# A ViT tower block on one core: fewer warm-up products, a reordered token stage, and the last group's variances by TensorE

## The chip, the cores and the metric

The kernel runs on one core of one Trainium2 chip. The metric is device time in microseconds (us) of one execution, and the median over several runs is what is compared. A change of about 0.5% is what a measurement of this kernel can tell from none.

## The reference, cut to what matters

The input x has shape (8, 64, 128, 64): batch, channel, time, variable. Everything is float32.

```
patches of 16 steps with stride 8 along time (the last 8 steps padded with the edge value)
x_emb = concat(real, imag) of rfft(patch, norm="ortho"), over frequency and channel;  h = x_emb @ W.T   -> (8, 1024, 64)
h = layernorm(h + attention(h))      attention: 8 heads, no softmax, causal mask:
                                     sum over heads of (mask * (s Q_h) s^T) (E_h s^T)^T
h = layernorm(h + moe(h))            moe: gates w = softmax(mean over batch(h) @ Wr + br);
                                     8 experts of three layers with batch norm and relu, summed with w
layernorm(v) = (v - mean v) / sqrt(var v + 1e-5) over the 64 features, without scale and shift
```

The means are folded into the weights (a centring matrix and centred output weights), so that the kernel needs only variances: the mean of the squares over the 64 features, then root, reciprocal and product.

## The kernel before, in words

Batches are worked on in four pairs, the two of a pair in the lower and the upper 64 partitions. Features lie along partitions and tokens along columns. Five engines run their own instruction lists, written out by hand, and meet only at semaphores; there is no planner.

**Start.** SyncE loads the token weights `wg`, then x by pairs in four pieces each (L244 to L253). The pieces of pair 2 wait for the end of token unit 1, those of pair 3 for the end of unit 3, since they use the buffer again. TensorE runs `keep_clock(4, 256)` (L939): products of a tile of zeros, 128 rows by 256 columns, whose result nobody reads. Then it makes the 16 patch weights `a_w` from `wg` (L941 to L947), ScalarE and VectorE copy them out of PSUM (L382 to L387, L571 to L576), and TensorE runs `keep_clock(4, 256)` once more (L1205) before it waits for them.

**Token stage.** `tokens(u)` (L949) is 64 products of 64 by 256, which give 8 of the 16 patches of one pair. Six such units cover pairs 0, 1 and 3. TensorE issues unit 5 with `scores(0, 0)` between its halves (L967). Each unit's result is copied out of PSUM twice, once to its own rows and once to the other 64, so that both halves of the partitions hold it: ScalarE for batch j = 0 (L401), VectorE for j = 1 (L582), four copies of 64x256 each. ScalarE splits unit 5 around its copies of `queries(1, 0)` (L489, L495). Pair 2 is made another way: `both_patches`, `odd_patches` and `even_patches` (L988 to L1020) from differences that VectorE takes (`odd_differences` L678, `even_differences` L693), joined in `add_shared` (L701), whose rows GpSimd copies to the other half (L322 to L328). TensorE's order is tokens 0, 1, 2, token_rows(0), queries(0,0), tokens 3, both_patches(0), queries(0,1), both_patches(1), state_and_rows(0), a transpose of the batch-norm parameters, odd_patches, the centring of E (`e_mm`, L1235), even_patches, tokens 4 and 5 (L1205 to L1243).

Between these stands work for later: VectorE's copy `par` (L727), `reciprocal_roots` (L717, 128x256 each), the batch-norm chain (L736 to L750), the copy `e_c` (L753), and ScalarE's root of `s2_bc` (L475), after which VectorE inverts and GpSimd multiplies it (L332 to L334).

**Attention.** `for m in range(NG)` (16 groups of 256 tokens of a pair; L347 GpSimd, L491 ScalarE, L800 VectorE, L1347 TensorE), software-pipelined.

**Experts and end.** 32 steps of three layers. The last group of 512 tokens ends in two halves h of 256: `layer3_end` (L1442), `residual_end` on VectorE (L900), `out_rows_end` with two transposes of 128x128 (L1454), then the square of the transposed rows on ScalarE (L557 to L561), their sum by a VectorE reduction (L912 to L917), root (L562), reciprocal and product (L918 to L926), and the store (L281).

## Time and profile before

| | us |
|---|---|
| median of 3 runs | 318.13 |
| the three runs | 319.55, 317.71, 318.13 |
| the profiled execution, its own time | 318.57 |
| its span, first to last instruction | 316.7 |
| TensorE busy | 309.5 (98%) |
| VectorE, ScalarE, GpSimd busy | 221.5, 159.7, 59.8 |

PE is TensorE's matmul side and PEld its weight loads, DVE is VectorE, ACT ScalarE, POOL GpSimd, SP SyncE. Times in views are counted from the first instruction. The 1.9 us between span and own time lie around the span. A float32 product is two matmul records and two loads, a transpose is one of each. All helpers' products carry the line of `mm`, L931, so that they are told apart by the tiles they name.

### The profile page before, as it was taken

The numbers are of one execution on the slowest core, as the hardware profiler recorded it, in microseconds if no ns is written. First come the engines' busy times: TensorE is split into PE (matmuls) and PEld (weight loads), VectorE is DVE, ScalarE is ACT, GpSimd is POOL, SyncE is SP. The second block draws the span as 40 slices with busy tenths as digits, with TensorE's granted clock in tenths as the row PEclk, the third lists the DMA queues.
The fourth block names the chain that finished last, engine by engine and source line by source line (L and its number), as shares of the span: only waits on it lengthen the run. The fifth ranks groups of instructions, "written<-read, shape, count | busy, mean of one in ns | idle before, by whom it ended". The sixth has DMA issues, their size and how long they took to land.

```text
span 316.7 us, 12231 instructions
## 1 busy us (share of the span) xinstructions
PE 309.5 (98%) x5345; PEld 243.1 (77%) x5345; DVE 221.5 (70%) x374; ACT 159.7 (50%) x295; POOL 59.8 (19%) x135
## 2 busy tenths in 40 slices
PE   8999999999999999999999999999999999999994
PEld 6678988886998888998879898896554655677752
DVE  2133899957676687666786678646898778787885
ACT  3033650336545554545635755454648658556731
POOL 0000003405512332312332122200401101110100
PEclk9999999999999999999999999999999999999998
DMA  7999886010000000000000002300000042010012
GB/s 271 391 364 377 370 305 258 2 36 4 2 2 5 2 2 4 3 3 2 4 2 4 2 2 64 79 2 2 0 2 2 2 135 72 33 35 2 33 35 66
DMA packets 8039, 23.62 MB, mean 75 GB/s; under 512 B 1668, under 2 KB 4268, under 8 KB 6964
## 3 DMA queue, kind: packets, MB, share of 16 engines
q1 hardware_dynamic: 6948, 21.72, 19.0%
q10 hardware_dynamic: 1040, 1.14, 1.1%
q8 instruction: 42, 0.69, 0.9%
q14 instruction: 9, 0.07, 0.1%
HBM read 20.73 MB, written 2.13 MB: 72 GB/s over the span
## 4 chain that ended last, share of the span: by engine, by line
PE 91%; DVE 5%; ACT 2%; issue 1%; DVEq 0%; ACTq 0%
PE bank L931 91%; DVE s_t L587 1%; DVE s_t L709 1%; ACT s_t L406 1%; DVE x_t L682 1%; DVE swp L749 0%; ACT w_t L432 0%; ACT q_sb L419 0%; DVE e_c L753 0%; DVE o_ln L923 0%; ACT h L455 0%; DVE x_t L688 0%; PE bank L1460 0%; DVE warm L570 0%; DVE o_ln L871 0%
## 5 line engine op out<-in xcount | busy, mean ns | idle before, releaser
L432 ACT ACTIVATE w_t<-bank 128x512 f32<-128x512 f32 x63 | 34.3, 595 | 40.5 <-PE bank L931 40.5
L840 DVE SCALAR_TENSOR_TENSOR h2w<-bank,nb,w_bc 128x512 f32<-128x512 f32 x64 | 44.8, 745 | 7.4 <-PE bank L931 6.8
L931 PE MATMUL bank<-x_sb,a_w 64*64 64x256 f32 (+1 forms) x832 | 45.9, 371 | 0.0
L634 DVE TENSOR_TENSOR o_sb<-bank,dup 128x512 f32<-128x512 f32 x64 | 41.1, 684 | 4.5 <-PE bank L931 4.1
L931 PEld LDWEIGHTS bank<-x_sb,a_w 64*64 64x64 f32 x832 | 37.3, 133 | 7.7 <-issue 0.7
L931 PE MATMUL bank<-h,w_s 64*64 64x512 f32 x256 | 38.3, 595 | 0.3 <-ACT h L455 0.3
L310 POOL TENSOR_TENSOR g_sb<-g_sb,st_sb 128x64 f32<-128x64 f32 x60 | 19.2, 320 | 100.8 <-DVE st_sb L606 39.7
L931 PE MATMUL bank<-x_t,w_s 64*64 64x512 f32 x256 | 37.5, 591 | 0.0
L455 ACT ACTIVATE h<-bank,scb 128x512 f32<-128x512 f32 x32 | 24.9, 777 | 25.1 <-PE bank L931 24.9
L931 PE MATMUL bank<-s_t,q_w 64*64 64x256 f32 x512 | 37.2, 381 | 0.0
L406 ACT ACTIVATE s_t<-bank 64x256 f32<-64x256 f32 x24 | 14.7, 611 | 41.4 <-PE bank L931 41.2
L931 PE MATMUL bank<-q_sb,s_t 64*64 64x256 f32 x512 | 35.2, 377 | 0.2 <-DVE s_t L587 0.2
L931 PE MATMUL bank<-o_sb,s_tok 64*64 64x256 f32 x512 | 35.2, 376 | 0.0
L419 ACT ACTIVATE q_sb<-bank 128x512 f32<-128x512 f32 x64 | 35.0, 607 | 0.3 <-PE bank L931 0.2
L931 PE MATMUL bank<-q_sb,g_sb 64*64 64x256 f32 x480 | 34.5, 382 | 0.4 <-ACT w_t L432 0.4
L642 DVE RECIPROCAL rstd<-std 128x256 f32<-128x256 f32 x16 | 28.0, 1752 | 6.5 <-ACT std L445 6.4
L931 PE MATMUL bank<-w_t,e_c 64*64 64x256 f32 x512 | 31.5, 376 | 0.0
L931 PE MATMUL bank<-h2w,wo_c 64*64 64x512 f32 (+1 forms) x256 | 29.8, 563 | 0.0
L623 DVE COPY sums<-bank 128x256 f32<-128x256 f32 x16 | 6.8, 425 | 32.3 <-PE bank L931 32.3
L587 DVE COPY s_t<-bank 64x256 f32<-64x256 f32 x24 | 14.4, 601 | 20.8 <-PE bank L931 20.5
L931 PEld LDWEIGHTS bank<-w_t,e_c 64*64 64x64 f32 x512 | 26.8, 133 | 1.3 <-issue 0.5
L931 PEld LDWEIGHTS bank<-q_sb,s_t 64*64 64x64 f32 x512 | 23.7, 133 | 5.4 <-issue 0.6
(132 smaller groups left out, 447.4 us busy)
## 6 DMA issues: line engine op xcount, KB each, us to landing
x_sb<-in_x SPq DMA_DIRECT2D x8, 1152.0 KB, 8.7
x_sb<-in_x SPq DMA_DIRECT2D x8, 896.0 KB, 12.5
w_bc<-w_dram SPq DMA_DIRECT2D x4, 512.0 KB, 6.9
result<-o_ln SPq DMA_DIRECT2D x7, 256.0 KB, 2.2
wg<-in_L_tok_W SPq DMA_DIRECT2D x1, 306.0 KB
e_nat<-in_L_attn_E ACTq DMA_DIRECT2D x2, 128.0 KB, 12.4
g_bc<-in_L_ffn_g ACTq DMA_DIRECT2D x1, 256.0 KB, 14.4
s_bc<-in_L_ffn_v ACTq DMA_DIRECT2D x1, 256.0 KB, 14.9
```

The source lines that it names most:

```text
L310: nc.gpsimd.tensor_tensor(g_sb[:, p, at + k, 0, :], g_sb[:, p, (at + k - 1) % (2 * KC), 0, :], st_sb[:, k, :], ALU.add).then_inc(g_own, 1)
L406: last = nc.scalar.activation(unit_rows(p, half, 0, c, dst), bank[unit_bank(u)][ROWS[c], 0:GT].rearrange("p (n v) -> p n v", n=4), ACT.Copy)
L419: nc.scalar.activation(q_sb[:, m % 2, j, 2 * xx:2 * xx + 2, :], bank[q_bank[j]][:, :].rearrange("p (a t) -> p a t", a=2), ACT.Copy).then_i ...
L432: nc.scalar.activation(dst, bank[w_bank[j]][:, :].rearrange("p (k h t) -> p k h t", k=2, h=HP), ACT.Copy).then_inc(w_done, 1)
L455: nc.scalar.activation(h1[:, s % 2, j, :], bank[z1_bank(s, j)][:, :], ACT.Relu, bias=rows[:, 1, ep:ep + 1], scale=rows[:, 0, ep:ep + 1]).t ...
L587: last = nc.vector.tensor_copy(unit_rows(p, half, 1, c, dst), bank[unit_bank(u) + 1][ROWS[c], 0:GT].rearrange("p (n v) -> p n v", n=4))
L623: nc.vector.tensor_copy(sums[:, :], bank[r_bank[0]][:, 0:GT]).then_inc(half_done, 1)
L634: nc.vector.tensor_tensor(o_sb[:, hh % 2, h2, :].rearrange("p (a t) -> p a t", t=CH), bank[p_bank[h2]][:, :].rearrange("p (a t) -> p a t", ...
L642: nc.vector.reciprocal(rstd[:, :], std[:, :]).then_inc(rstd_done, 1)
L682: nc.vector.tensor_tensor(x_dif[:, f, 4 * half:4 * half + n, :], x_two[:, f, 8 * half + 2:8 * half + 2 * n + 1:2, :], x_two[:, f, 8 * half ...
L840: nc.vector.scalar_tensor_tensor(h2w[:, n % 2, j, ep, :], bank[z2_bank(s, j)][:, :], nb2[:, ep:ep + 1], w_bc[:, ep, cols], ALU.max, ALU.mu ...
L931: return nc.tensor.matmul(o, lhs_t, rhs, start=start, stop=stop, skip_group_check=True)
```

## The change

At the start, 4 + 4 products of zeros become 3 + 1. ScalarE takes the copy `par` from VectorE, and its root of `s2_bc` moves from before `queries(0, 0)` to behind the batch-norm roots. On VectorE, `e_c` moves up ahead of the batch-norm chain and both `reciprocal_roots` move back, the second behind `mask_scores(0, 0)`. On TensorE, `state_and_rows(0)` moves ahead of `both_patches(1)`. Of unit 5, ScalarE and VectorE copy only the own rows, two copies each and ScalarE's without a split, and GpSimd copies them to the other rows (four copies of 64x256, new semaphore `last_copy`), behind its product of `s2_bc`, three fills and four new fills of `pair_mean`, and ahead of `add_states(1)`; TensorE waits for `last_copy` before it first uses pair 3. At the end, the squares of the last group are taken from `y_sb`, by features, beside the transposes. TensorE then multiplies each square tile (128x128, as the stationary side) by `pair_mean`, two columns that hold 1/64 in the rows of one batch each, which gives the variances of both batches by token, and ScalarE takes the root from PSUM. The two VectorE reductions go away.

```diff
--- before.py
+++ after.py
@@ -80,6 +80,8 @@
         red = sb("red", [128, 3, HALF_FT])
         g2_bc = sb("g2_bc", [128, EXP, D])
         s2_bc = sb("s2_bc", [128, EXP, D])
+
+        pair_mean = sb("pair_mean", [128, 2])
         eps_ln = sb("eps_ln", [128, 1])
         eps_bn = sb("eps_bn", [128, 1])
         root_first = sb("root_first", [128, 1])
@@ -158,8 +160,8 @@
         fills, q_dup, w1_dup, w2_dup, w2_ready = sem("fills"), sem("q_dup"), sem("w1_dup"), sem("w2_dup"), sem("w2_ready")
         a_mm, a_act, a_dve, pad_done = sem("a_mm"), sem("a_act"), sem("a_dve"), sem("pad_done")
         tok_mm, t_act, t_dve = sem("tok_mm"), sem("t_act"), sem("t_dve")
-        a_sum_done, both_mm, both_done, even_mm, t_add, t_copy, odd_dif, even_dif = [
-            sem(n) for n in ("a_sum_done", "both_mm", "both_done", "even_mm", "t_add", "t_copy", "odd_dif",
+        a_sum_done, both_mm, both_done, even_mm, t_add, t_copy, last_copy, odd_dif, even_dif = [
+            sem(n) for n in ("a_sum_done", "both_mm", "both_done", "even_mm", "t_add", "t_copy", "last_copy", "odd_dif",
                              "even_dif")]
         e_mm, e_done, par_mm, par_done, bn_sqrt, bn_step = (sem("e_mm"), sem("e_done"), sem("par_mm"), sem("par_done"),
                                                             sem("bn_sqrt"), sem("bn_step"))
@@ -337,6 +339,16 @@
             nc.gpsimd.memset(bo2[:, :], 0.0).then_inc(fills, 1)
             nc.gpsimd.memset(gate[:, :, :], 0.0).then_inc(fills, 1)
             pool.wait_ge(fills, 6)
+            for j in range(2):
+                for half in range(2):
+                    nc.gpsimd.memset(pair_mean[ROWS[half], j:j + 1], 1.0 / D if j == half else 0.0).then_inc(fills, 1)
+            pool.wait_ge(fills, 10)
+            for j in range(2):
+                pool.wait_ge((t_act, t_dve)[j], NU)
+                for c in range(2):
+                    nc.gpsimd.tensor_copy(unit_rows(PAIRS - 1, 1, j, c, 1 - c), unit_rows(PAIRS - 1, 1, j, c, c)).then_inc(
+                        last_copy, 1)
+                    pool.wait_ge(last_copy, 2 * j + c + 1)
             add_states(1)
             pool.wait_ge(s2_done, 1)
             pool.wait_ge(w2_loaded, 16)
@@ -398,16 +410,16 @@
                 act.dma_start(dst[:, :, :], a.partition_broadcast(128)).then_inc(bc_loaded, 16)
             act.dma_start(br_sb[:, :], br.partition_broadcast(128)).then_inc(bc_loaded, 16)
 
-            def tokens(u, blocks=(0, 1)):
+            def tokens(u):
                 p, half = UNIT_PAIRS[u // 2], u % 2
                 act.wait_ge(tok_mm, 2 * u + 1)
-                for c in blocks:
-                    for dst in range(2):
+                for c in range(2):
+
+                    for dst in (c,) if u == NU - 1 else range(2):
                         last = nc.scalar.activation(unit_rows(p, half, 0, c, dst),
                                                     bank[unit_bank(u)][ROWS[c], 0:GT].rearrange("p (n v) -> p n v", n=4),
                                                     ACT.Copy)
-                if blocks[-1] == 1:
-                    last.then_inc(t_act, 1)
+                last.then_inc(t_act, 1)
 
             def queries(m, xx):
                 a = 2 * m + xx
@@ -470,29 +482,28 @@
             tokens(0)
             tokens(1)
             tokens(2)
-            act.wait_ge(bc_loaded, 48)
-            act.wait_ge(fills, 2)
-            nc.scalar.activation(s2_bc[:, :, :], s2_bc[:, :, :], ACT.Sqrt, bias=eps_bn[:, :]).then_inc(s2_sqrt, 1)
             queries(0, 0)
             tokens(3)
             queries(0, 1)
             for j in range(2):
                 act.wait_ge(both_mm, j + 1)
                 nc.scalar.activation(m_sb[:, j, :], bank[BOTH_BANK + j][:, 0:GT], ACT.Copy).then_inc(both_done, 1)
+            act.wait_ge(par_mm, 1)
+            nc.scalar.activation(par[:, :, :].rearrange("p n e -> p (n e)"), bank[par_bank][:, 0:NPAR * EP],
+                                 ACT.Copy).then_inc(par_done, 1)
             act.wait_ge(par_done, 1)
             act.wait_ge(fills, 2)
             for n in range(2):
                 last = nc.scalar.activation(bn_tmp[:, n, :], par[:, 5 * n + 4, :], ACT.Sqrt, bias=eps_bn[:, :])
             last.then_inc(bn_sqrt, 1)
+            act.wait_ge(bc_loaded, 48)
+            nc.scalar.activation(s2_bc[:, :, :], s2_bc[:, :, :], ACT.Sqrt, bias=eps_bn[:, :]).then_inc(s2_sqrt, 1)
             tokens(4)
-
-            tokens(NU - 1, (0,))
+            tokens(5)
 
             for m in range(NG):
                 if m + 1 < NG:
                     queries(m + 1, 0)
-                    if m == 0:
-                        tokens(NU - 1, (1,))
                 else:
                     act.wait_ge(bn_step, 7)
                     hidden1(0)
@@ -555,15 +566,18 @@
             out_square(NF - 2)
             out_root(NF - 2)
             for h in range(2):
-                act.wait_ge(yt_mm, NF + h)
+
+                act.wait_ge(y_done, NF + h)
                 act.wait_ge(var2_done, NF - 1)
-                nc.scalar.activation(sqf[:, 2 * h:2 * h + 2, :], bank[t_end[h]][:, 0:HT].rearrange("p (a b) -> p a b", a=2),
+                nc.scalar.activation(sqf[:, 2 * h:2 * h + 2, :],
+                                     y_sb[:, 1, HT * h:HT * h + HT].rearrange("p (q t) -> p t q", t=2),
                                      ACT.Square).then_inc(sqf_done, 1)
             for h in range(2):
-                act.wait_ge(var2_done, NF + h)
+                act.wait_ge(yt_mm, NF + h)
                 act.wait_ge(rstd2_done, NF - 1)
-                nc.scalar.activation(std2[:, 2 * h:2 * h + 2, :], var2[:, 2 * h:2 * h + 2, :], ACT.Sqrt, bias=eps_ln[:, :],
-                                     scale=1.0 / D).then_inc(std2_done, 1)
+                nc.scalar.activation(std2[:, 2 * h:2 * h + 2, :],
+                                     bank[t_end[h]][:, HT:HT + 4].rearrange("p (t j) -> p t j", t=2), ACT.Sqrt,
+                                     bias=eps_ln[:, :]).then_inc(std2_done, 1)
 
         @block.vector
         def _(dve):
@@ -583,7 +597,7 @@
                 p, half = UNIT_PAIRS[u // 2], u % 2
                 dve.wait_ge(tok_mm, 2 * u + 2)
                 for c in range(2):
-                    for dst in range(2):
+                    for dst in (c,) if u == NU - 1 else range(2):
                         last = nc.vector.tensor_copy(unit_rows(p, half, 1, c, dst),
                                                      bank[unit_bank(u) + 1][ROWS[c], 0:GT].rearrange("p (n v) -> p n v",
                                                                                                      n=4))
@@ -720,16 +734,16 @@
                 nc.vector.reciprocal(s2_bc[:, at, :], s2_bc[:, at, :]).then_inc(s2_rec, 1)
 
             odd_differences(0)
-            reciprocal_roots(0)
             tokens(3)
             odd_differences(1)
-            dve.wait_ge(par_mm, 1)
-            nc.vector.tensor_copy(par[:, :, :].rearrange("p n e -> p (n e)"),
-                                  bank[par_bank][:, 0:NPAR * EP]).then_inc(par_done, 1)
             even_differences()
             states(0)
             token_rows(1)
-            reciprocal_roots(1)
+            dve.wait_ge(e_mm, 1)
+            for var in range(2):
+                last = nc.vector.tensor_copy(e_c[:, var, :, :].rearrange("p h d -> p (h d)"), bank[q_bank[var]][:, 0:GT])
+            last.then_inc(e_done, 1)
+            reciprocal_roots(0)
             add_shared(0)
             add_shared(1)
 
@@ -748,12 +762,9 @@
             nc.vector.tensor_copy(swp[0:64, :, :], scb[64:128, :, 0, :])
             nc.vector.tensor_copy(swp[64:128, :, :], scb[0:64, :, 0, :]).then_inc(bn_step, 1)
             nc.vector.tensor_scalar(nb2[:, :], scb[:, 1, 1, :], -1.0, None, ALU.mult).then_inc(bn_step, 1)
-            dve.wait_ge(e_mm, 1)
-            for var in range(2):
-                last = nc.vector.tensor_copy(e_c[:, var, :, :].rearrange("p h d -> p (h d)"), bank[q_bank[var]][:, 0:GT])
-            last.then_inc(e_done, 1)
             tokens(4)
             mask_scores(0, 0)
+            reciprocal_roots(1)
             tokens(5)
 
             def output_weights():
@@ -910,12 +921,6 @@
             out_scale(NF - 2)
             residual_end(1)
             for h in range(2):
-                dve.wait_ge(sqf_done, NF + h)
-                dve.wait_ge(std2_done, NF - 1)
-                nc.vector.tensor_reduce(var2[:, 2 * h:2 * h + 2, :],
-                                        sqf[:, 2 * h:2 * h + 2, :].rearrange("p a (j d) -> p a j d", j=2), AX.X,
-                                        ALU.add).then_inc(var2_done, 1)
-            for h in range(2):
                 dve.wait_ge(std2_done, NF + h)
                 nc.vector.reciprocal(rstd2[:, 2 * h:2 * h + 2, :], std2[:, 2 * h:2 * h + 2, :]).then_inc(rstd2_done, 1)
                 dve.wait_ge(rstd2_done, NF + h)
@@ -936,7 +941,7 @@
                     mm(bank[unit_bank(1)][:, 0:columns], warm[:, 0:128], warm[:, 0:columns])
 
             pe.wait_ge(warm_zeroed, 1)
-            keep_clock(4, 256)
+            keep_clock(3, 256)
             pe.wait_ge(wg_loaded, 16)
             for i in range(2):
                 for k in range(4):
@@ -1025,6 +1030,8 @@
                 else:
                     pe.wait_ge(t_act, 2 * UNIT_PAIRS.index(p) + 2)
                     pe.wait_ge(t_dve, 2 * UNIT_PAIRS.index(p) + 2)
+                if p == PAIRS - 1:
+                    pe.wait_ge(last_copy, 4)
 
             def queries(m, xx):
                 c, p = m // PAIRS, m % PAIRS
@@ -1202,7 +1209,7 @@
                         last = mm(bank[at[q]][ROWS[j], 0:FT // 2], bo2[ROWS[q], :], gate_t[ROWS[q], hf, :])
                 last.then_inc(wbo_mm, 1)
 
-            keep_clock(4, 256)
+            keep_clock(1, 256)
             pe.wait_ge(a_act, 2)
             pe.wait_ge(a_dve, 2)
             tokens(0)
@@ -1219,8 +1226,9 @@
             pe.wait_ge(t_dve, 3)
             both_patches(0)
             queries(0, 1)
+
+            state_and_rows(0)
             both_patches(1)
-            state_and_rows(0)
             pe.wait_ge(par_loaded, 16 * NPAR)
             pe.wait_ge(q_done, 4)
             nc.tensor.transpose(bank[par_bank][:, 0:NPAR * EP], par_rows[:, :],
@@ -1457,10 +1465,15 @@
                 pe.wait_ge(h2w_done, 2 * NS - 2)
                 yv = y_sb[:, 1, HT * h:HT * h + HT].rearrange("p (q t) -> p t q", t=2)
                 for a in range(2):
-                    last = nc.tensor.transpose(bank[t_end[h]][:, 128 * a:128 * a + 128], yv[:, a, :], ident[:, :])
+                    nc.tensor.transpose(bank[t_end[h]][:, 128 * a:128 * a + 128], yv[:, a, :], ident[:, :])
+
+                pe.wait_ge(sqf_done, NF + h)
+                for a in range(2):
+                    last = mm(bank[t_end[h]][:, HT + 2 * a:HT + 2 * a + 2], sqf[:, 2 * h + a, :], pair_mean[:, :])
                 last.then_inc(yt_mm, 1)
 
 
+            pe.wait_ge(fills, 10)
             for ep in range(EP - 1):
                 layer3_end(ep, 0)
             layer3_end(0, 1)
```

## Rows read from the trace of the kernel before

**Rows 1.** The page: busy time of TensorE; the chain in order of time, its longest piece.

```profile
PE 309.5 (98%) x5345; PEld 243.1 (77%) x5345; DVE 221.5 (70%) x374; ACT 159.7 (50%) x295; POOL 59.8 (19%) x135
...
72.91 148.39 PE bank L931 x2816
```

**Rows 2.** Timeline of TensorE, start: start us, us, engine, line, operation, idle before.

```profile
1.45 3.78 PE L931 MATMUL bank<-warm 128*128 128x256 f32 x8 [1.45 <-DVE warm L570]
5.16 1.98 PE L931 MATMUL bank<-wg 72*64 72x64 f32 x32
7.07 3.78 PE L931 MATMUL bank<-warm 128*128 128x256 f32 x8
10.78 13.65 PE L931 MATMUL bank<-x_sb,a_w 64*64 64x256 f32 x252
```

**Rows 3.** Weight loads of the token products until 10.95 us, and from 11.15 to 17 us.

```profile
L931 PEld LDWEIGHTS bank<-x_sb,a_w x8: 178/178/185, 10.8 to 10.9; 64*64 64x64 f32 x8
...
L931 PEld LDWEIGHTS bank<-x_sb,a_w x112: 133/133/134, 11.1 to 16.9; 64*64 64x64 f32 x112
```

**Rows 4.** Window 5 to 8 us (ends: clock, DMA share, GB/s); landings of x issued 1.2 and 26.3.

```profile
5.00:8.00 3.00, 3.00 (x35) 2.63 (x35) 1.61 (x4) 1.50 (x4) 0.00 (x0) 1.00 1.03 427
...
DMA to landing us min/median/max: 6.0/6.0/6.0
...
DMA to landing us min/median/max: 14.8/14.8/14.8
```

**Rows 5.** Timeline of VectorE, the copies of the patch weights.

```profile
6.33 1.77 DVE L574 COPY a_w<-bank 64x256 f32<-64x256 f32 x4 [4.94 <-PE bank L931]
```

**Rows 6.** Timelines of VectorE and TensorE, 40 to 50 us.

```profile
40.12 2.45 DVE L587 COPY s_t<-bank 64x256 f32<-64x256 f32 x4 [1.31 <-PE bank L931]
...
44.62 0.69 DVE L688 TENSOR_TENSOR x_t<-x_sb 128x512 f32<-128x512 f32 x1
...
45.45 3.69 PE L931 MATMUL bank<-x_t,a_w 64*64 64x256 f32 x64 [0.47 <-DVE x_t L688]
```

**Rows 7.** Timelines of VectorE and TensorE, 50 to 64 us.

```profile
50.66 1.74 DVE L720 RECIPROCAL s_bc<-s_bc 128x256 f32<-128x256 f32 x1
53.08 4.20 DVE L709 TENSOR_TENSOR s_t<-bank,m_sb 64x512 f32<-64x512 f32 x4 [0.68 <-PE bank L931]
...
60.33 0.76 DVE L753 COPY e_c<-bank 128x256 f32<-128x256 f32 x2
61.01 2.41 DVE L587 COPY s_t<-bank 64x256 f32<-64x256 f32 x4
...
63.56 1.09 PE L931 MATMUL bank<-q_sb,s_t 64*64 64x256 f32 x16 [0.15 <-DVE s_t L587]
```

**Rows 8.** Timelines of ScalarE and TensorE, 68 to 73 us.

```profile
70.51 1.24 ACT L406 ACTIVATE s_t<-bank 64x256 f32<-64x256 f32 x2
71.77 1.09 ACT L432 ACTIVATE w_t<-bank 128x512 f32<-128x512 f32 x2
...
72.91 0.45 PE L931 MATMUL bank<-q_sb,g_sb 64*64 64x256 f32 x4 [0.37 <-ACT w_t L432]
```

**Rows 9.** Timeline of GpSimd, 52 to 75 us.

```profile
52.14 0.85 POOL L316 COPY g_sb<-g_sb 64x256 f32<-64x256 f32 x2
...
58.80 1.27 POOL L334 TENSOR_TENSOR s_bc<-s_bc,g_bc 128x512 f32<-128x512 f32 x1
...
73.16 1.51 POOL L310 TENSOR_TENSOR g_sb<-g_sb,st_sb 128x64 f32<-128x64 f32 x4 [4.46 <-DVE st_sb L606]
```

**Rows 10.** Timeline of all engines, the end.

```profile
311.86 0.31 PEld L1460 LDWEIGHTS bank<-ident,y_sb 128*128 128x128 f32 x2 [0.28 <-DVE y_sb L905]
...
312.40 0.38 ACT L560 ACTIVATE sqf<-bank 128x256 f32<-128x256 f32 x1 [0.21 <-PE bank L1460]
...
313.27 0.30 ACT L565 ACTIVATE std<-var,eps_ln 128x4 f32<-128x4 f32 x1 [0.29 <-DVE var L915]
...
313.90 0.42 DVE L923 TENSOR_TENSOR o_ln<-bank,rstd 128x256 f32<-128x256 f32 x1
```

## The prediction, made before the kernel was built

> **What bounds the kernel now.** I read the page first: TensorE is busy 309.5 of 316.7 us, and the chain of waits has one piece of 148.39 us on it, from 72.91 on [rows 1]. So VectorE's 221.5 us and the other engines matter only where TensorE stands still, and there are three such kinds of place near the change: the start, before real work flows; single waits inside the token stage; and the end, after TensorE's last sums. I went through these with the timelines. What is won before 72.91 us should arrive at the end undiminished, as TensorE then works on without a gap until 221.3 us.
>
> The start: products of zeros for 3.78 us, patch weights for 1.98, zeros for 3.78 again, and the first token product at 10.78 [rows 2]. That wait is one of issue only: VectorE has copied the last patch weights at 8.10 [rows 5], and the first piece of x landed at 1.2 + 6.0 = about 7.3 [rows 4]. The clock column says 1.00 there [rows 4], but the durations say that this stretch is at the lower of the two levels, 1.2 GHz: a weight load of 64x64 takes 178 ns until 10.95 and 133 ns from 11.15 on [rows 3]. The rise to 2.4 GHz lies at about 10.9 us, after 3.8 us of full products of zeros.
>
> **The change, part by part.**
>
> *Start.* The first block loses one of four products. At 3.78/4 it is 0.94 us with its tail; by its even steps 0.85. How much of that moves `wg`'s products forward depends on when `wg` landed, which no row shows. Behind it in the queue, the 1152 KB of the first piece land at 7.3, and at 427 GB/s [rows 4] they take 2.7, so `wg` was there at about 4.6. Its products would then start at about 4.65 instead of 5.16: 0.5 us (bounds 0 and 0.85). The copies of `a_w` end at 8.10 - 0.5 = 7.6. The second block, now one product, ends by about 7.4, and x is there at 7.3. So token unit 0 starts at 7.65 instead of 10.78, 3.13 us earlier. But it now starts at half rate. If the clock still rises at 10.93, the 3.28 us until then do 1.64 us worth of full-rate work; before, it was 0.08. **Gain 1.55 us.** Bounds: 3.13 if the rise comes forward with the work; nothing if it comes at 13.9, since 3.13 = (13.9 - 7.65)/2. I take 1.55 since the stretch 7.65 to 10.93 is again full of products, only real ones in place of zeros. The Trainium skill ("TensorE: Matmul & The Clock Gate", the section on the clock gate) says that the throttled state is the default, that activity releases it, and that the moment differs from run to run of the same kernel; by that rule alone the zeros taken out cost nothing, since whatever is issued first runs at the low rate anyhow, and the gain would lie anywhere between these bounds.
>
> Is the data there? The tokens run 1.6 us ahead of before. Landings don't move with them, as the DMA engines are full (share 1.03 [rows 4]). The tightest is the last piece of pair 2, landed at 26.3 + 14.8 = 41.1 [rows 4]. `both_patches(1)` needs it. In its old place it would start at about 42.2 - 1.6 = 40.6 and wait; behind `state_and_rows(0)` it starts at about 41.8, and does not.
>
> *Order of the middle* (times in the old frame; all shift together). `state_and_rows(0)` ahead of `both_patches(1)` must wait for the copies of unit 3, which end at 42.57 [rows 6]; TensorE would reach it at 41.9 and stand 0.65. Behind them come 0.8 and 1.75 us of work and the transpose, to 45.4. But `odd_patches` waits for VectorE's last difference, at 45.3, anyhow, and starts at 45.45 [rows 6]. The old wait there is used up by the new one: zero, at worst -0.1. ScalarE's copy of `par`, its roots and the table load that comes with them lie between 45.9 and 49, where it is idle until 59.99; the reader of `par_done` on TensorE comes at 48.9. Zero; without that cover it would be 2.5.
>
> *VectorE's moved work.* After the even differences (ending near 49.9) it now does two copies, `e_c` (0.76) and one `reciprocal_roots` (1.74): 49.9 + 0.75 + 0.76 + 1.74 = 53.1, when `add_shared` starts now too [rows 7]. Then `e_c` no longer stands ahead of the copies of unit 4 [rows 7]: they end 0.6 earlier, and TensorE, whose next slot was at 63.25, no longer waits to 63.56 for them. **Gain 0.3** (0.15 by the idle time written in the row, up to 0.35). The second `reciprocal_roots` fits between `mask_scores(0, 0)`, done at 65.7, and unit 5 at 68: 1.74 of 2.2 us. Zero.
>
> *Unit 5.* ScalarE's two later copies, 1.24 us at 70.51, go, and with them what pushed `w_t` to 71.77 [rows 8]. TensorE's products for `w_t` are there from 70.9 and 71.2, so `w_t` is done at about 72.1 instead of 72.86. TensorE, through with its small products by 72.4 to 72.5, goes on at once instead of at 72.91. **Gain 0.4** (0.37 to 0.5). GpSimd takes over: its product of `s2_bc` (1.27, now not before 67.6, as it waits for the second reciprocal), seven fills (0.7), and four copies at 0.39 with handshakes, 1.8 us [rows 9], end near 71.6. Queued behind is `add_states(1)`, which isn't released until 73.16 [rows 9], or 72.7 after the gain. TensorE needs `last_copy` only at `state_and_rows(2)`, some 3 us after 72.9. Zero, with 1 us of room.
>
> *The end.* Before: second half of `y_sb` ready at 311.8, transposes from 311.86, square 0.38 at 312.40, reduction, root at 313.27, and 1.05 us from the root's start to the end of the last product at 314.32 [rows 10]. After: the squares are made beside the transposes, and the reductions go. New are two products per half, four passes with loads of 128 columns. Such a product at 2.4 GHz is in no row. Two loads of that size span 0.31 us [rows 10], and with two columns to move the loads set the pace: I take 0.11 each, 0.45 a half (bounds 0.4 and 0.9). The first half's passes end at 312.15 and hold the second half's transposes up by 0.3; those take 0.5, the passes 0.45, so the root starts at 313.1, less the 0.05 by which waits overlap, or ~313.0. **Gain 0.3** (0.5 to -0.7: with 0.9 a half the first half's end at 312.6, the transposes at 313.1, the second's at 314.0). By the same page of the Trainium skill, section "LDWEIGHTS", a load takes its columns over 1.2 ns, 107 ns for 128 columns, which is the value taken.
>
> **Sum.** 1.55 + 0.3 + 0.4 + 0.3 = 2.55. Against the profiled execution's own 318.57: **316.0 us**. That execution stood 0.44 above the median of the three runs, 318.13, so against the median this is -0.7%.
>
> **The rivals.**
>
> *The clock rises earlier* with the work, at 9.5 or before. Start gain 3.13 - (9.5 - 7.65)/2 = 2.2, up to 3.13: 315.4 to 314.4. For it: continuous work now begins earlier by itself. Against: 3.6 us of work from 1.45 to 5.1 and the weights' products did not raise it. Chance 0.15.
>
> *The clock rises later*, near 13.9, since the wait for `a_w` is now bare, or the weight loads of 64 columns between products count for less. The start gives about 0, the rest 1.0: 317.6 (317.0 to 318.2). For it: nothing in the trace shows a rise under 64x64 tiles alone. Chance 0.20.
>
> *Slower: the clock stays low through unit 1.* Start at 7.65, full rate from r: the start loses (r - 7.65)/2 - 3.13, and the rest gives 1.0 back; it decides from r = 15.9 on. At r = 20 it is 3.05 lost: 320.6. For it: TensorE now stands idle before `wg` and before `a_w`, and no row shows the clock rising after such waits. Against: after 7.65 nothing stops it, as x's later pieces land ahead of a unit at half rate. Chance 0.05.
>
> *The end or GpSimd doesn't do what it says.* The two-column passes cost 0.9 a half, or `last_copy` comes late and holds `add_states(1)` by 1 us: the end or the middle gives nothing, 316.4 to 317.2. Chance 0.10.
>
> **How the numbers follow.** The forecast as worked out has 0.50, its own range 315.1 to 316.8 (the bounds of `wg`'s landing, of the two waits and of the end). Taking in part of both clock rivals, the 8-in-10 range is 314.8 to 317.9. Faster by over 0.5% means under 316.5: most of the forecast (0.42), all of the earlier rise (0.15), some of the last (0.04): 0.61. Slower by over 0.5% is over 319.7: 0.04. The rest, 0.35, is within 0.5%, which is about what a measurement of this kernel can tell from no change.
>
> **What would show it.** In the changed profile: the first token product near 7.65, loads of 178 ns until about 10.9 and 133 after; unit 0's copies start at about 16.5 instead of 18.0; `odd_patches` still released by VectorE or just after the transpose; no idle time before `scores(0, 0)` and before `inter(0, 1)`, the latter some 2.2 us earlier than 72.91; GpSimd's four copies over before `add_states(1)`; from the last half of `y_sb` to the end of the last product 2.2 instead of 2.5 us. I am wrong if the loads stay at 178 ns far past 11, if a new wait on x or on GpSimd stands on TensorE, or if the last root starts no earlier after `y_sb` than now.

## The result, and the profile after

The changed kernel took 314.35 us in the median of 6 runs (313.40 to 315.22), the kernel before 318.24 (6 runs, 317.71 to 319.55). The ratio is 0.9868, interval 0.9845 to 0.9890: 3.9 us or 1.3% faster, where 316.0 (314.8 to 317.9) was forecast. The profiled execution took 313.56 us, with a span of 311.7.

From the profile's page, the busy times, and from the chain in order of time (the work that ended last, followed back), as in [rows 1]:

```profile
PE 305.3 (98%) x5345; PEld 242.3 (78%) x5345; DVE 219.1 (70%) x369; ACT 158.5 (51%) x294; POOL 62.9 (20%) x143
```

```profile
0.75 3.95 DMA wg<-in_L_tok_W
...
41.99 174.85 PE bank L936 x3321
```

TensorE now works without an entry of idle time from 41.99 on; before, the long piece without a wait began at 72.91. The chain begins with a transfer, the landing of `wg`. The start, as in [rows 2]: columns are start us, us, engine, line, operation.

```profile
1.46 2.93 PE L936 MATMUL bank<-warm 128*128 128x256 f32 x6 [1.46 <-DVE warm L584]
4.74 1.15 PE L936 MATMUL bank<-wg 72*64 72x64 f32 x32 [0.35 <-DMA wg<-in_L_tok_W]
5.83 0.70 PE L936 MATMUL bank<-warm 128*128 128x256 f32 x2
7.34 3.90 PE L936 MATMUL bank<-x_sb,a_w 64*64 64x256 f32 x68 [0.82 <-DVE a_w L588]
```

The loads that go with `wg`, in the kernel before and in this one (ns, min/median/max):

```profile
L931 PEld LDWEIGHTS bank<-wg x32: 182/227/231, 5.2 to 6.7; 72*64 72x64 f32 x32
```

```profile
L936 PEld LDWEIGHTS bank<-wg x32: 133/138/138, 4.7 to 5.6; 72*64 72x64 f32 x32
```

The same 32 products take 1.98 us there and 1.15 here. So in this execution TensorE was at 2.4 GHz, the upper of its two clock levels, from 4.74 on, and not from about 10.9. Unit 0 starts at 7.34, near the 7.65 forecast, but at full rate.

Unit 5 and the hand-over to GpSimd, the answers to [rows 8, 9]:

```profile
67.29 1.09 ACT L444 ACTIVATE w_t<-bank 128x512 f32<-128x512 f32 x2 [0.61 <-PE bank L936]
```

```profile
68.43 1.09 PE L936 MATMUL bank<-q_sb,g_sb 64*64 64x256 f32 x16
```

```profile
63.95 1.27 POOL L336 TENSOR_TENSOR s_bc<-s_bc,g_bc 128x512 f32<-128x512 f32 x1 [8.69 <-issue]
...
66.27 2.69 POOL L349 COPY s_t<-s_t 64x256 f32<-64x256 f32 x4
69.26 1.52 POOL L312 TENSOR_TENSOR g_sb<-g_sb,st_sb 128x64 f32<-128x64 f32 x4 [0.30 <-DVE st_sb L620]
```

ScalarE's `w_t` now waits for TensorE, no longer TensorE for it: no idle time before `inter(0, 1)`. GpSimd's copies took 2.69 us, not 1.8, and left 0.3 us of room ahead of `add_states(1)`, not 1.

The end, the answers to [rows 10]:

```profile
306.92 0.42 DVE L916 TENSOR_TENSOR y_sb<-bank,x1b 128x256 f32<-128x256 f32 x1
...
307.40 0.38 PEld L1468 LDWEIGHTS bank<-ident,y_sb 128*128 128x128 f32 x2
...
307.87 0.52 PEld L936 LDWEIGHTS bank<-pair_mean,sqf 128*128 128x128 f32 x4
...
308.51 0.26 ACT L578 ACTIVATE std<-bank,eps_ln 128x4 f32<-128x4 f32 x1 [0.55 <-PE bank L936]
...
309.02 0.42 DVE L928 TENSOR_TENSOR o_ln<-bank,rstd 128x256 f32<-128x256 f32 x1
```

From the start of the last half of `y_sb` to the end of the last product it is 2.53 us, against 2.94 before.

**Stages on a common footing.** The moment of the clock's rise (from 1.2 to 2.4 GHz) differs from one execution to the next, and single runs of one kernel therefore fall into groups of close times, called clusters below. So I compare traces stage by stage: ScalarE's first copy of unit 0 ("unit 0"), from there to the first product of `odd_patches`, from there to the first `w_t`, from there to the last half of `y_sb`, and on to the end of the last product. The start times are from the timelines, in us.

| kernel (profiled execution) | unit 0 | to odd_patches | to w_t | to y_sb | to the end |
|---|---|---|---|---|---|
| before, first profile | 18.01 | 27.44 | 26.32 | 239.61 | 2.94 |
| before, second profile (e17) | 15.52 | 29.08 | 26.32 | 239.62 | 2.94 |
| changed | 14.50 | 27.49 | 25.30 | 239.63 | 2.53 |
| e1, start alone | 15.93 | 29.16 | 26.31 | 239.59 | 2.94 |
| e8, root and reciprocals alone | 15.49 | 27.44 | 26.01 | 239.59 | 2.94 |
| e2, start undone | 15.84 | 27.45 | 25.31 | 239.70 | 2.53 |
| e7, unit 5 undone | 14.47 | 27.46 | 25.99 | 239.65 | 2.53 |
| e3, end undone | 14.36 | 27.49 | 25.31 | 239.65 | 2.94 |

The second and third rows differ by 1.02 + 1.59 + 1.02 + 0.41 - 0.01 = 4.03 us, near the 3.9 between the medians. The first row hides the second of these terms, and shows the first as 3.5. The prediction was made from the first row.

### The profile page after: what moved, and what is told of

Read it like the earlier page. It is cut to its first block, busy times and chain, and to the rows that moved or that the text cites. A ratio compares the mean times of both kernels' runs of the same rounds, so it can differ in the third digit from the quotient of the medians.

```text
span 311.7 us, 12233 instructions
## 1 busy us (share of the span) xinstructions
PE 305.3 (98%) x5345; PEld 242.3 (78%) x5345; DVE 219.1 (70%) x369; ACT 158.5 (51%) x294; POOL 62.9 (20%) x143
## 3 DMA queue, kind: packets, MB, share of 16 engines
q10 hardware_dynamic: 1040, 1.14, 1.1%
## 4 chain that ended last, share of the span: by engine, by line
PE 95%; DVE 2%; DMA 1%; ACT 0%; issue 0%; ACTq 0%
PE bank L936 94%; DMA wg<-in_L_tok_W 1%; DVE s_t L601 1%; DVE x_t L696 1%; DVE a_w L588 1%; PE bank L1468 0%; ACT h L467 0%; DVE x_t L702 0%; DVE o_ln L928 0%; ACT std L578 0%; ACT ex L472 0%; DVE rstd L925 0%; ACTq L465 0%
## 5 line engine op out<-in xcount | busy, mean ns | idle before, releaser
L648 DVE TENSOR_TENSOR o_sb<-bank,dup 128x512 f32<-128x512 f32 x64 | 41.1, 684 | 5.3 <-PE bank L936 5.0
L936 PEld LDWEIGHTS bank<-x_sb,a_w 64*64 64x64 f32 x832 | 40.0, 133 | 5.8 <-ACT a_w L397 1.2
L936 PE MATMUL bank<-s_t,q_w 64*64 64x256 f32 x512 | 37.4, 381 | 0.0
L419 ACT ACTIVATE s_t<-bank 64x256 f32<-64x256 f32 x22 | 13.6, 616 | 38.1 <-PE bank L936 38.0
L936 PEld LDWEIGHTS bank<-s_t,q_w 64*64 64x64 f32 x512 | 26.0, 132 | 2.3
```

What stands on the lines that cost most here:

```text
L419: last = nc.scalar.activation(unit_rows(p, half, 0, c, dst), bank[unit_bank(u)][ROWS[c], 0:GT].rearrange("p (n v) -> p n v", n=4), ACT.Copy)
L648: nc.vector.tensor_tensor(o_sb[:, hh % 2, h2, :].rearrange("p (a t) -> p a t", t=CH), bank[p_bank[h2]][:, :].rearrange("p (a t) -> p a t", ...
L936: return nc.tensor.matmul(o, lhs_t, rhs, start=start, stop=stop, skip_group_check=True)
```

## The experiments

Edits are against the changed kernel unless they say "before". Times are medians; where single runs fall into clusters, they are given.

**e1: the start alone**, against the kernel before (both `keep_clock` lines).

```diff
-            keep_clock(4, 256)
+            keep_clock(3, 256)
             pe.wait_ge(wg_loaded, 16)
...
-            keep_clock(4, 256)
+            keep_clock(1, 256)
             pe.wait_ge(a_act, 2)
```

> The kernel before with only the two blocks of zero products cut (3 and 1). Theory A (the moment at which TensorE's clock rises is not tied to the start of the real work, so the earlier start is worth between 1.5 and 3.5 us, depending on the execution): 2.0 to 3.0 us less than before in the median, 315.2 to 316.2 us, and single runs that spread by 1.5 us or more. Theory B (the start gives the forecast 1.55 us and the rest of the measured gain came from the middle and the end): 1.5 us less, 316.7 us.

317.84 us (11 runs, 317.48 to 318.26), ratio 0.9985, interval 0.9976 to 0.9993: 0.5 us. Both theories fall; the start on its own is worth little. Its timelines say why, ScalarE first, then VectorE and TensorE:

```profile
32.28 1.28 ACT L475 ACT_TABLE_LOAD   x1
37.46 0.72 ACT L475 ACTIVATE s_bc<-s_bc,eps_bn 128x512 f32<-128x512 f32 x1 [3.90 <-DMA br_sb<-in_L_ffn_br]
38.20 1.08 ACT L419 ACTIVATE q_sb<-bank 128x512 f32<-128x512 f32 x2
39.17 2.42 ACT L406 ACTIVATE s_t<-bank 64x256 f32<-64x256 f32 x4
```

```profile
38.21 1.75 DVE L720 RECIPROCAL s_bc<-s_bc 128x256 f32<-128x256 f32 x1 [2.03 <-ACT s_bc L475]
39.88 2.33 DVE L587 COPY s_t<-bank 64x256 f32<-64x256 f32 x4
```

```profile
45.09 2.17 PE L931 MATMUL bank<-x_t,a_w 64*64 64x256 f32 x36 [1.89 <-DVE x_t L688]
```

ScalarE stands before the root until `br_sb` lands, the last of three broadcasts that share the semaphore `bc_loaded`. The root doesn't read `br_sb`. VectorE's reciprocal waits for the root, the copies and differences of unit 3 stand behind both, and TensorE waits 1.89 us. Nor does its landing stand still: here it is at 37.4 us, against 33.3 in the first profile of the kernel before. ScalarE was ready for the root at 33.56, so a landing at 33.3 would have cost nothing. The prediction had said "Landings don't move with them"; more on this under e17.

**e2: the start undone** (blocks of 4 and 4).

> The changed kernel with the blocks of zero products put back to 4 and 4. Theory A: the middle and the end give 1.4 us as the two traces show (0.36 + 0.65 + 0.4), so about 316.8 us. Theory B: they give 2.4 us, so about 315.9 us. In its trace the first token product stands near 10.8 us again.

314.50 us (4 runs, 314.19 to 314.94), 0.15 above the changed kernel's median. Theory A is off by 2.3 us, B by 1.4, and the first token product stands at 8.67 us, not near 10.8. Its stages behind unit 0 are those of the changed kernel; unit 0 is at 15.84, since its clock rose within `wg`'s products and the second block of zeros ran at full rate (1.99 us for the same four products that took 3.78 in [rows 2]).

**e8: the root alone**, against the kernel before. ScalarE's root goes behind the batch-norm roots, VectorE's reciprocals go back; no other edit.

```diff
             tokens(2)
-            act.wait_ge(bc_loaded, 48)
-            act.wait_ge(fills, 2)
-            nc.scalar.activation(s2_bc[:, :, :], ...).then_inc(s2_sqrt, 1)
             queries(0, 0)
...
             last.then_inc(bn_sqrt, 1)
+            act.wait_ge(bc_loaded, 48)
+            nc.scalar.activation(s2_bc[:, :, :], ...).then_inc(s2_sqrt, 1)
```

> The kernel before with ScalarE's root of s2_bc behind the batch-norm roots and VectorE's two reciprocals moved back, nothing else. Theory C (the root's wait for the last broadcast, br_sb, held up ScalarE and VectorE, and through them TensorE, in most executions of the kernel before): most of the gain, 2.0 to 2.8 us less than before, 315.6 to 316.4 us, and no idle time before the root that holds up the copies of unit 3. Rival D (the gain of the middle lies in unit 5 and in e_c): 0.4 us at most, 318.0 us.

315.85 us (6 runs, 315.70 to 316.18), ratio 0.9921, interval 0.9905 to 0.9937. Theory C holds: 2.5 us less, of 3.9 for the whole change. Against the second profile of the kernel before (e17) the stages give 1.6 and 0.3 of it; for the rest it is likely that all six runs of e8, which lie within 0.5 us around its profiled one, had its early rise, and those of the kernel before either kind. The stage to `odd_patches` is 27.44 again. The stage to `w_t` is 0.31 shorter as well, although `e_c` was not moved; the last section has what is known of the reason.

**e9: the root in its old place, but waiting for its own input**, against the kernel before.

```diff
-                act.dma_start(dst[:, :, :], a.partition_broadcast(128)).then_inc(bc_loaded, 16)
+                act.dma_start(dst[:, :, :], a.partition_broadcast(128)).then_inc(
+                    v2_loaded if a is v2 else bc_loaded, 16)
...
-            act.wait_ge(bc_loaded, 48)
+            act.wait_ge(v2_loaded, 16)
```

> The kernel before, in its order, but the root waits only for its own input: the broadcast of v2 has a semaphore of its own, and br_sb is waited for where it is used. Theory C: the root starts 3 to 5 us earlier than with br_sb's landing at about 37, so 1.8 to 2.8 us less than before, 315.6 to 316.6 us. Theory D: no change, 318.4 us. If it gains far less than e8_root_only, the order itself (root and reciprocal ahead of the copies of unit 3) costs, not the landing.

316.48 us (12 runs): eight at 315.94 to 316.63, four at 318.42 to 318.67. So most of it was the landing, not the order. Against e8 some 0.4 us are left (315.85 against the eight), of which the stage to `w_t` has 0.3, the difference named under e8; so little is left for the order. The profiled execution is one of the four, and its clock rose near 10.8 us: unit 0 at 17.95. That the eight are the executions with an early rise is read from their times; no profile has one of them. With the wait gone, the clock's rise shows in the times, 2.3 us between clusters; the kernel before had absorbed most of it.

**e17: the kernel before, unchanged, profiled again.**

> The kernel before, unchanged, for a second profile of it. Theory C: most of its executions have an early rise of the clock (near 5 to 6 us), unit 0 is done at about 15.5 us instead of 18.0, and ScalarE then stands 2 to 5 us before its root of s2_bc until br_sb lands (35 to 37 us), after which odd_patches starts at 45 us as in the first profile, 2 us later behind unit 0 than there (29.5 instead of 27.4). Rival: the rise is near 10.9 us again, and nothing waits for br_sb.

318.11 us; this profiled execution took 317.75. What theory C says of such an execution holds: unit 0 is at 15.52, `odd_patches` starts at 44.60, and ScalarE waits 3.81 us. How many executions are of this kind, the times of this kernel don't show.

```profile
31.87 1.28 ACT L475 ACT_TABLE_LOAD   x1
36.97 0.72 ACT L475 ACTIVATE s_bc<-s_bc,eps_bn 128x512 f32<-128x512 f32 x1 [3.81 <-DMA br_sb<-in_L_ffn_br]
```

In the first profile the root starts right behind its table load, with no idle time:

```profile
34.32 1.28 ACT L475 ACT_TABLE_LOAD   x1
35.61 0.72 ACT L475 ACTIVATE s_bc<-s_bc,eps_bn 128x512 f32<-128x512 f32 x1
```

`br_sb` had landed at 33.3 there, 2.3 us before the root started, and the trace doesn't print a wait that has ended. Its issue and its landing, in the first profile and then in the second:

```profile
L399 ACTq DMA_DIRECT2D br_sb<-in_L_ffn_br x1: 448/448/448, 14.6 to 14.6; - x1
DMA to landing us min/median/max: 18.7/18.7/18.7
...
L399 ACTq DMA_DIRECT2D br_sb<-in_L_ffn_br x1: 449/449/449, 14.7 to 14.7; - x1
DMA to landing us min/median/max: 22.2/22.2/22.2
```

Issued at the same time, it lands 3.6 us later in the second. So ScalarE's earlier arrival (2.5 us) would not have made a wait by itself: at 33.15 it was ready, and a landing at 33.3 would have held it up by 0.15 us instead of 3.81. What goes with the later landing, in all 19 profiles, is how early x's loads for pair 2 are issued, which wait for the end of token unit 1. The first of them is issued at 25.0 us in the first profile and in e9, and `br_sb` then takes 18.7 us to land; at 24.1 in e4, with 19.5; at 23.6 in e13, with 20.4; at 21.3 to 23.1 in the other fifteen, with 22.0 to 22.9. That the earlier loads hold the small one back is argued; no run keeps them back while the tokens run early.

**e11: the root back ahead of `queries(0, 0)`**, VectorE's reciprocals left where the change put them.

> The changed kernel with ScalarE's root of s2_bc, and its wait for the last broadcast, back ahead of queries(0, 0); VectorE's reciprocals stay moved. If the way from the landing to TensorE led through ScalarE (its copies of unit 3 late by 1 to 1.5 us): 1 us or more slower, 315.3 us or more. If it led through VectorE's reciprocal alone: within 0.4 us of the changed kernel.

315.33 us (5 runs, 315.06 to 315.85), but the clock of its profiled execution rose only near 9 us, and its stage to `odd_patches` is 27.94, 0.45 above the changed kernel's. TensorE waits 0.81 us for ScalarE's copies of unit 3 ahead of `state_and_rows(0)`. So with TensorE in its new order some 0.45 us go through ScalarE alone, between the two expectations. That the rest of the 1.6 us needs VectorE's reciprocal behind the root is what is left over; no run has that alone.

**e7: unit 5 undone**, four copies each on ScalarE and VectorE and none on GpSimd.

> The changed kernel with unit 5 copied out of PSUM as before, four copies each on ScalarE (split around the queries) and VectorE and none on GpSimd. Theory A: TensorE waits before inter(0, 1) again by 0.4 to 0.65 us, so 0.4 to 0.7 us slower than the changed kernel, about 314.9 us. A rival (the copies were hidden, and the middle's gain came from the order of VectorE's work): no difference, and no idle time before inter(0, 1).

314.49 us, single runs at 314.49 (three), 315.74 and 316.03. Cluster by cluster 0.7 to 0.8 above the changed kernel; by stage 0.69. The wait is back at the place named:

```profile
69.06 1.09 PE L932 MATMUL bank<-q_sb,g_sb 64*64 64x256 f32 x16 [0.37 <-ACT w_t L438]
```

The written idle time is 0.37, counted from the modelled end of the last small product; from that product's start it is 0.6 us, near the 0.69 of the stage. The rival falls.

**e3: the end undone.**

> The changed kernel with the last group's variances made by square, reduction and root as before. Theory A and the two traces (2.52 us from the last half of y_sb to the last product now, 3.0 before): 0.4 us slower than the changed kernel, about 314.8 us, with the last product ending 0.4 us later behind y_sb. Theory B: the end is worth more, 0.9 us: 315.3 us.

315.02 us (six runs: 313.85 to 314.32 and 315.73 to 315.96). By stage 0.41, as theory A had it.

**e12: the two-column products made twice.**

```diff
-                for a in range(2):
+                for a in (0, 1, 0, 1):
                     last = mm(bank[t_end[h]][:, HT + 2 * a:HT + 2 * a + 2], sqf[:, 2 * h + a, :], pair_mean[:, :])
```

> The changed kernel with each two-column product of the last group's variances made twice, one after the other, into the same columns. If such a pass costs about 0.11 us, as forecast: 4 more passes per half, of which those of the second half lie on the chain and those of the first push the second's transposes: 0.4 to 0.9 us slower, 314.8 to 315.2 us. If it cost 0.2 us each (the other bound): 0.9 to 1.7 us slower.

In its trace eight passes take 0.98 us of loads where four took 0.52, and the last stage is 3.27 instead of 2.53: 0.74 us for four more passes on either half, at 0.11 to 0.12 us of loads for each pass added. The price is as forecast. The median, 315.42 (314.40 to 316.08), lies above the first range; its runs mix clusters, and the 0.74 of the stage is within the 0.4 to 0.9.

```profile
308.26 0.98 PEld L936 LDWEIGHTS bank<-pair_mean,sqf 128*128 128x128 f32 x8
```

**e10: `state_and_rows(0)` behind `both_patches(1)` again.**

> The changed kernel with state_and_rows(0) behind both_patches(1) again. The prediction's claim: neutral, or a small loss (up to 0.6 us) in executions with an early start, as both_patches(1) would reach x's last piece of pair 2 before it lands (39.4 us); so 314.4 to 315.0 us. Rival: faster by 0.1 to 0.3 us, since the wait for the copies of unit 3 (0.10 us idle at 39.2 in the changed kernel's trace) goes.

315.41 us (5 runs, 315.01 to 315.50), but with a late rise in its profile, near 9.9 us (unit 0 at 16.07); the stage to `odd_patches` is 27.45 against 27.49. The order is neutral there, and the median, 1.1 above the changed kernel's, alone would have misled. Whether it pays in an execution with an early rise, where x's last piece is nearer, stays open: no profile of e10 with one was taken.

**The start, with the wait gone.** e4 leaves out all zero products, e5 has 3 and 4, e6 has 4 and 1, and e13 to e16 ran side by side.

> The changed kernel without any product of zeros. Theory C for the start (zeros cost little, because they bring the rise of the clock forward, to about where the real work starts): the rise comes later, after 7.5 us, token unit 0 starts at about 7.3 and runs at half rate for some us; 1 to 3 us slower than the changed kernel, 315.5 to 317.5 us. Theory A (zeros in front of the work are plain cost): no slower than the changed kernel, 314.3 us or less.

> The changed kernel with four zero products again in the second block (3 and 4). Theory C for the start: within 0.5 us of the changed kernel in the median, 314.0 to 314.9 us, and with less spread, since executions with an early rise pay about 0.7 us for the zeros at full rate and those with a late rise pay nothing. Theory A: three products at half rate are 2.6 us of delay, so 1.3 to 2.6 us slower, 315.6 us or more.

> The changed kernel with four zero products in the first block (4 and 1). Theory C for the start (what counts is when the clock rises, and a zero product costs something only where the rise doesn't pay for it): 314.0 to 314.7 us, like the changed kernel. Theory A (each zero product at half rate is 0.43 to 0.85 us of delay): 0.4 to 0.8 us slower.

> The changed kernel once more, unchanged, beside the next three on one chip. Theory E (the clock rises either early, near 5 us, or late, near 10, and the blocks of zeros change how often, and what each case costs): times in two clusters, near 313.6 and 315.1 us, about half of the runs in each; median anywhere between, 313.5 to 315.2.

> Blocks of 4 and 4 in the changed kernel, once more. Theory E: clusters near 314.5 (most runs) and near 317 (2 in 10, as the kernel with v2's own semaphore had 4 of 12); so 0.9 to 1.2 us slower than the changed kernel cluster by cluster, and in the mean 0.4 to 1.0 us slower. Rival F (the cut start is worth nothing, as the first medians of 314.5 and 314.35 suggested): the same times, within 0.3 us, in mean and cluster.

> Blocks of 4 and 1 once more. Theory E: an early cluster at 313.9 to 314.4, 0.4 us behind the changed kernel's early one, with fewer late runs than the changed kernel; in the mean equal or up to 0.4 us faster.

> Blocks of 4 and 2: in an execution with an early rise the second product of zeros (0.43 us at full rate) lies in the 0.82 us in which TensorE waits for the copies of a_w, so it costs nothing there; in a late one it costs 0.2 to 0.4 us. Theory E: early cluster 313.9 to 314.4 like 4 and 1, and the fewest late runs of the four.

| zero products | runs, us | mean |
|---|---|---|
| 0 and 0 (e4) | 315.46 to 316.71, six | 316.08 |
| 3 and 1 (changed, e13) | five at 313.40 to 313.88, seven at 314.68 to 315.59 | 314.53 |
| 3 and 4 (e5) | four at 314.00 to 314.28, two at 316.19 and 316.28 | 314.83 |
| 4 and 4 (e2, e14) | nine at 314.19 to 314.94, one at 317.16 | 314.80 |
| 4 and 1 (e6, e15) | nine at 313.90 to 314.42 | 314.18 |
| 4 and 2 (e16) | five at 313.97 to 314.43, one at 316.01 | 314.54 |

Early and late below mean the rise of the clock; where there is no profile of a run, it is inferred from the cluster of its time. Theory A (zeros are plain cost) falls with e4: without them the rise came only near 12 us and unit 0 was at 17.14. e13's profile caught the late case of the changed kernel:

```profile
4.69 1.98 PE L936 MATMUL bank<-wg 72*64 72x64 f32 x32 [0.30 <-DMA wg<-in_L_tok_W]
6.59 1.22 PE L936 MATMUL bank<-warm 128*128 128x256 f32 x2
7.75 3.59 PE L936 MATMUL bank<-x_sb,a_w 64*64 64x256 f32 x32
```

`wg`'s products take 1.98 us again, unit 0 starts 0.4 us later than in the early case, and by 11 us it has begun 32 matmul records where the early case had begun 68; its copies are at 16.56 instead of 14.50. So the cut start is worth about 0.9 us where the clock rises early in both kernels, and 2 where it rises late (by the one late run with 4 and 4). Late rises are commoner with it: 7 of 12 against 1 of 10, and with the other kernels whose clusters stand apart (e3 and e7 with 3 and 1, e8 and e9 with 4 and 4) 12 of 23 against 5 of 28. In the mean over all runs that leaves 0.3 us. By cluster theory E holds and F falls; the mean is 0.3, under E's 0.4 to 1.0 and just within F's 0.3, and is less than these runs can tell from nothing. The version with 4 and 1 had no late run in nine, and the lowest mean of all that were run: 314.15 us in the median of both series, ratio 0.9851 in the second, interval 0.9833 to 0.9869. Against the changed kernel it is 0.35 us in the mean, which the intervals don't separate; in the early cluster it is 0.5 behind, so there a product of zeros is a cost. e5's three further products cost 0.5 us in the early cluster (0.7 expected) and 1.1 in the late one, where nothing was expected, and its spread is not smaller. e16's second product costs nothing in the early cluster, as expected, but with 1 late run of 6 it doesn't have the fewest.

## Why the prediction was wrong

Step by step:

- **"Zero; without that cover it would be 2.5"**, for ScalarE's moved root. This step failed, and by the most. I looked at where the root goes, not at what it waited for where it stood. `wait_ge(bc_loaded, 48)` ties it to the landing of a broadcast it doesn't read, and two engines were queued behind. Moved, it gives 1.6 us by stage and 2.5 in the median (e8, e9, e17).
- **"Landings don't move with them."** This step failed as well, and the first rests on it: with `br_sb` landing at 33.3, as in the profile I read, the root would have waited for almost nothing even 2.5 us earlier. In executions with an early start it lands at 35.8 to 37.4 (e1, e8, e17 and the changed kernel). x's last piece of pair 2 moved too, the other way: it landed at 39.4 in the changed kernel, not at 41.1. I asked whether x's pieces would be there, and asked it of no other transfer.
- **The start, 1.55 (0 to 3.13).** `wg` lands at about 4.7 and unit 0 starts at 7.34, near the 4.65 and 7.65 worked out. What failed was taking the rise at 10.9 from one profiled execution as the kernel's own. In e17 it rose near 5.6 us, and by e9's clusters it does so in 8 executions of 12. From e17 to the changed kernel the start is worth 1.0, from the first profile 3.5, outside the stated bounds; alone (e1) it gave 0.5. The rival with the earlier rise (0.15) came close to the measured time, but by luck: in it the cut start brings the rise forward, and the runs show early rises becoming rarer.
- **The two errors met.** A late rise of the clock went with an early landing of `br_sb` and hid the wait for it; so the profile I read was the one in which the wait costs nothing. The kernel before took about the same with either rise, 317.75 and 318.57 in the two profiled executions.
- **"Gain 0.3" on VectorE.** Right in size (0.31), wrong in mechanism: e8 has it without moving `e_c`. With `e_c` moved as well, VectorE only waits, 0.72 us, before its copies of unit 4 in the changed kernel.
- **Unit 5, 0.4.** Right mechanism, term mis-sized: 0.69 (e7). TensorE came at 68.43, at once behind its small products; 0.58 us lay between these in the trace before.
- **GpSimd, zero with 1 us of room.** Zero is right, the room was 0.3: the copies cost 2.69, not 1.8.
- **The end, 0.3.** 0.41, with the passes at the 0.11 forecast (e12).
- **The order of `state_and_rows(0)`.** Neutral, as said; its use against a late piece of x was not shown.

The terms other than start and root were to give 1.0 and gave 1.4. Start and root were to give 1.55 and nothing, and gave 1.0 and 1.6. What was missing is above all the root's wait.

## What to carry to other kernels

Before costing an instruction that is moved, write down what it waits for in its old place and when that arrives, above all a shared semaphore whose last transfer the instruction doesn't read; a wait that was met in time is invisible in the trace and can become the bound when the work ahead of it speeds up. Don't take landings as fixed either: where loads are released by the work, look for other transfers that come in later when the work is sped up (here a landing went from 33.3 to 37 us with it). Where the first microseconds run at an unsteady clock, take at least two profiles of the kernel before, and compare stages from the first steady event, not end times. Zero products ahead of the work are here an insurance: 4 and 4 cost 0.9 us more than 3 and 1 in the early cluster, and none at all 1.6 more in the mean.

## What the runs showed of the hardware

**A copy of 8 columns that takes 1.15 us.** The kernel before, VectorE, beside GpSimd's product that runs from 58.80 to 60.07 [rows 9] (in its second profile the copy takes 1.14 us, beside the same product):

```profile
58.77 0.17 DVE L748 COPY swp<-scb 64x8 f32<-64x8 f32 x1
58.95 1.15 DVE L749 COPY swp<-scb 64x8 f32<-64x8 f32 x1
```

In e8, where GpSimd's product is elsewhere:

```profile
56.43 0.16 DVE L747 COPY swp<-scb 64x8 f32<-64x8 f32 x1
```

The copy starts behind GpSimd's and ends with it, at 60.10; this is the best account of the 0.3 us that I had put down to `e_c`, as nothing else of e8 touches VectorE's way from `add_shared` to unit 4's copies. That the copy is short again with the product elsewhere is shown (e8, e7 and the changed kernel); that it is a lock is argued. The Trainium skill ("SBUF — State Buffer", the section "Who interferes with whom") says that VectorE and GpSimd share one pair of ports, taken exclusively for a whole instruction by whichever issues first, and that a VectorE copy between SBUF tiles can need the pair. The trace agrees in the main: GpSimd's product had 1.12 us left when the copy started, and the copy took 1.15. It doesn't show the copy's own 0.16 us behind the product's end, but spans on GpSimd are rough. In the changed kernel a product of 8 rows by 64 columns takes 1.29 us beside GpSimd's at 72.44, where it took 0.21 before; nothing waits for it.

**The clock's rise.** With the same 4 and 4 blocks of zeros it came within `wg`'s products (e2, e8, e14, e17) or only near 10.8 us, after 3.7 more of zeros (the first profile, e9). The Trainium skill ("TensorE: Matmul & The Clock Gate", the section "What you observe") says that the moment varies from run to run, by 500 ns either way. The traces agree that it varies, but not in the size: with the same code the rise was near 5.6 us in one profile of the kernel before and near 10.9 in the other, and unit 0 was 2.5 us apart.
